# Routed experts: split weights in four buffers two blocks ahead, and a new order of steps on ScalarE and VectorE

## The chip, the cores and the metric

One core of one Trainium2 chip runs the whole kernel in one launch. The metric is the device time of a launch in microseconds (us); three runs of the kernel before gave 855.41 to 855.52, with a median of 855.51.

## The reference

The reference is one decoder layer in float32 on 128 x 64 tokens of width 128: an attention, a cross-attention against a context, and a mixture-of-experts feed-forward, each with a residual and a layer norm. The change lies in the feed-forward's routed part. Each of the 8192 tokens goes to its two best of eight experts (width 512):

```python
g = silu(einsum('td,edf->etf', flat, w1_e))
u = einsum('td,edf->etf', flat, w3_e)
out_e = einsum('etf,efd->etd', g * u, w2_e)
routed = einsum('te,etd->td', gates, out_e)      # gates: two per token are not zero
```

Eight small shared experts are added, and a last layer norm ends the layer.

## The kernel before

The program has four stages: `attention` (both attentions), `routing` (which token goes to which expert, and the first shared experts), `experts` (the routed part) and `combine` (the rest of the shared experts, the gates, the last norm). The change touches `experts` alone (lines 1143 to 1368).

`routing` has sorted the 16384 pairs of token and expert into NB = 71 blocks of BR = 256 rows, each block of one expert. `experts` walks over the blocks. All engines run the same steps: eight blocks written out, a loop of four blocks a turn (blocks 8 to 67), and the rest written out (`steps`, lines 1185 to 1193). Each engine works down its own list in order, and semaphores tie the lists together.

For block b:

- **POOL (GpSimd)**, lines 1198 to 1223, fetches the block's rows of x by two indirect DMAs of 128 rows (`gather`, line 1205) and sends the block's result to DRAM by two indirect DMAs (`scatter`, line 1213). The gathers of blocks 6 to 11 come first; then each turn is the two scatters of block b and the two gathers of block b + 8. Blocks 12 to 70 are gathered in this way, after the scatters of blocks 4 to 62. A scatter waits for `y_ok` of its block.
- **PE (TensorE)**, lines 1225 to 1281, transposes the rows two blocks ahead (line 1235) and computes g and u in two halves each. A half is six matmuls: two column groups by three products (w_hi x_hi, w_hi x_lo, w_lo x_hi; lines 1243 to 1245). Its step for block b is: g half 0, u half 0, the transposes of block b + 2, g half 1, u half 1, and then the 16 matmuls that give y of block b - 1 (line 1275). Before the step it waits for `w_hi_ok`, `w_lo_ok` and `x_lo_ok` of block b (lines 1254 to 1256); before a half of g it waits for `sg_ok` of the same half one block back, before a half of u for `h_ok` of the same half one block back; before y of block b - 1 it waits for both halves of h^T and for `y_ok` of block b - 3.
- **ACT (ScalarE)**, lines 1283 to 1327, copies the block's 1024 columns of w_hi (the expert's number is only known at run time, so the columns are copied to a fixed place, `w_high`), rounds x to its high part (`x_high`), applies silu to each half of g (`silu`, tile sg), and copies y out of PSUM (`take_y`, tile y, which then lets POOL scatter).
- **DVE (VectorE)**, lines 1329 to 1368, copies the block's columns of w_lo (`w_low`), takes the low part of x (`x_low`), and multiplies sg by u into h^T (`hidden`).

w_hi and w_lo have two buffers each, so the copies for block b + 1 are made in step b; they wait for `u_ps` (both halves of u of block b - 1). h^T has two buffers, so h^T of block b waits for y of block b - 2. ACT's order in a step, and DVE's, are:

```python
# ACT, step b
take_y(b - 2); silu(b, half 0); w_high(b + 1); silu(b, half 1); x_high(b + 2)
# DVE, step b
wait y_ps(b - 2); hidden(b, half 0); w_low(b + 1); hidden(b, half 1); x_low(b + 2)
```

Of the kernel before, what the change touches and what calls it, by code (L numbers as in the profile page):

```python
# [18 lines left out]
F32R = mybir.dt.float32r  # L19
# [3 lines left out]
ACT = mybir.ActivationFunctionType  # L23
# [4 lines left out]
P = 128  # L28
# [7 lines left out]
E, F, K = 8, 512, 2  # L36
# [1106 lines left out]
def experts(nc, sem, bank, m):  # L1143
# [6 lines left out]
    with stack:  # L1150
# [6 lines left out]
        def ring(name, shape, dt=F32, n=R):  # L1157
            return [sb(f"e_{name}{i}", shape, dt) for i in range(n)]
# [1 line left out]
        y = ring("y", [P, BT, D])  # L1160
        x_hi = ring("x_hi", [P, BR], F32R)
        x_lo = ring("x_lo", [P, BR], F32R)
        w_hi = ring("w_hi", [P, 2 * F], F32R, n=2)
        w_lo = ring("w_lo", [P, 2 * F], F32R, n=2)
        sg = ring("sg", [P, HC * BR], n=2)
        hT = ring("hT", [P, FC, BR], n=2)

        scattered = [sem(f"e_scattered{n}") for n in range(R)]
        w_hi_ok, w_lo_ok, xT_ps, x_hi_ok, x_lo_ok, g_ps, u_ps, sg_ok, h_ok, y_ps, y_ok = (
# [25 lines left out]
        def columns(w, at):  # L1195
            return w[:, :, :, :].rearrange("p e k f -> p (e k f)")[:, ds(at * (2 * F // P), 2 * F)]
# [28 lines left out]
        @block.tensor  # L1225
        def _(pe):
            at_reg = [pe.alloc_register(f"e_w2_at{n}") for n in range(2)]

            def transpose_x(b, j, r):

                if not isinstance(b, int) or b >= 2:
                    pe.wait_ge(x_lo_ok, b - 1)
                pe.wait_ge(gathered[home(b, r)], 16 * BT * turn(b, j))
                for t in range(BT):
                    last = nc.tensor.transpose(bank[6 + r % 2][:, t * P:(t + 1) * P], xg[home(b, r)][:, t, :], ident[:, :])
                last.then_inc(xT_ps, 1)

            def up(to, r, k, half):

                for i in range(HC):  # L1240
                    w = slice(k * F + (half * HC + i) * P, k * F + (half * HC + i + 1) * P)
                    at = to[:, i * BR:(i + 1) * BR]
                    nc.tensor.matmul(at, w_hi[r % 2][:, w], x_hi[r][:, :], start=True, stop=False)  # L1243
                    nc.tensor.matmul(at, w_hi[r % 2][:, w], x_lo[r][:, :], start=False, stop=False)  # L1244
                    last = nc.tensor.matmul(at, w_lo[r % 2][:, w], x_hi[r][:, :], start=False, stop=True)  # L1245
                return last

            for b in range(2):
                transpose_x(b, 0, b)

            def step(b, j, r, inner=False):
                par, other = r % 2, 1 - r % 2
                if inner or b < NB:
                    pe.wait_ge(w_hi_ok, b + 1)
                    pe.wait_ge(w_lo_ok, b + 1)
                    pe.wait_ge(x_lo_ok, b + 1)
                    for half in range(2):
                        n = b * 2 + half
                        if inner or b >= 1:
                            pe.wait_ge(sg_ok, n - 1)  # L1260
                        up(bank[half], r, 0, half).then_inc(g_ps, 1)
                        if inner or b >= 1:
                            pe.wait_ge(h_ok, n - 1)
                        up(bank[2 + half], r, 1, half).then_inc(u_ps, 1)
                        if half == 0 and (inner or b + 2 < NB):
                            transpose_x(b + 2, j + (r + 2) // R, (r + 2) % R)
                    pe.reg_load(at_reg[par], w_at[0:1, ds(b, 1)])
                if inner or 1 <= b <= NB:
                    at = pe.snap(at_reg[other], min_val=0, max_val=(E - 1) * P)
                    pe.wait_ge(h_ok, b * 2)  # L1270
                    if inner or b >= 3:
                        pe.wait_ge(y_ok, b - 2)
                    for t in range(BT):
                        for c in range(FC):
                            last = nc.tensor.matmul(bank[4 + other][:, t * D:(t + 1) * D],  # L1275
                                                    hT[other][:, c, t * P:(t + 1) * P],
                                                    w2[:, :, :].rearrange("p e f -> p (e f)")[:, ds(at * (F // P) + c * D, D)],
                                                    start=(c == 0), stop=(c == FC - 1))
                    last.then_inc(y_ps, 1)

            steps(pe, step)

        @block.scalar
        def _(act):
            at_reg = act.alloc_register("e_hi_at")

            def w_high(b, r):
                act.reg_load(at_reg, w_at[0:1, ds(b, 1)])
                at = act.snap(at_reg, min_val=0, max_val=(E - 1) * P)
                if not isinstance(b, int) or b >= 2:  # L1290
                    act.wait_ge(u_ps, b * 2 - 2)
                nc.scalar.activation(w_hi[r % 2][:, :], columns(w_hi_all, at), ACT.Copy).then_inc(w_hi_ok, 1)  # L1292

            def x_high(b, r):
                act.wait_ge(xT_ps, b + 1)
                nc.scalar.activation(x_hi[r][:, :], bank[6 + r % 2][:, 0:BR], ACT.Copy).then_inc(x_hi_ok, 1)

            def silu(n, half, first):
                act.wait_ge(g_ps, n + 1)
                if not first:  # L1300
                    act.wait_ge(h_ok, n - 1)
                nc.scalar.activation(sg[half][:, :], bank[half][:, :], ACT.Silu).then_inc(sg_ok, 1)  # L1302

            def take_y(b, j, r):
                act.wait_ge(y_ps, b + 1)
                if not isinstance(b, int) or b >= R:
                    act.wait_ge(scattered[r], 16 * BT * j)
                nc.scalar.activation(y[r][:, :, :].rearrange("p t d -> p (t d)"), bank[4 + r % 2][:, 0:BT * D],  # L1308
                                     ACT.Copy).then_inc(y_ok, 1)

            for b in range(2):
                w_high(b, b)
                x_high(b, b)

            def step(b, j, r, inner=False):
                if inner or 2 <= b <= NB + 1:
                    take_y(b - 2, j + (r - 2) // R, (r - 2) % R)
                if inner or b < NB:
                    silu(b * 2, 0, not inner and b < 1)
                if inner or 1 <= b and b + 1 < NB:  # L1320
                    w_high(b + 1, (r + 1) % R)
                if inner or b < NB:
                    silu(b * 2 + 1, 1, not inner and b < 1)
                if inner or b + 2 < NB:
                    x_high(b + 2, (r + 2) % R)

            steps(act, step)

        @block.vector
        def _(dve):  # L1330
            at_reg = dve.alloc_register("e_lo_at")

            def w_low(b, r):
                dve.reg_load(at_reg, w_at[0:1, ds(b, 1)])
                at = dve.snap(at_reg, min_val=0, max_val=(E - 1) * P)
                if not isinstance(b, int) or b >= 2:
                    dve.wait_ge(u_ps, b * 2 - 2)
                nc.vector.tensor_copy(w_lo[r % 2][:, :], columns(w_lo_all, at)).then_inc(w_lo_ok, 1)  # L1338

            def x_low(b, r):  # L1340
                dve.wait_ge(x_hi_ok, b + 1)
                nc.vector.tensor_tensor(x_lo[r][:, :], bank[6 + r % 2][:, 0:BR], x_hi[r][:, :].bitcast(F32),
                                        ALU.subtract).then_inc(x_lo_ok, 1)

            def hidden(n, half, par):
                dve.wait_ge(sg_ok, n + 1)
                dve.wait_ge(u_ps, n + 1)
                nc.vector.tensor_tensor(hT[par][:, half * HC:(half + 1) * HC, :].rearrange("p c n -> p (c n)"),  # L1348
                                        sg[half][:, :], bank[2 + half][:, :], ALU.mult).then_inc(h_ok, 1)

            for b in range(2):
                w_low(b, b)
                x_low(b, b)

            def step(b, j, r, inner=False):
                par = r % 2
                if inner or b < NB:
                    if inner or b >= 2:
                        dve.wait_ge(y_ps, b - 1)
                    hidden(b * 2, 0, par)  # L1360
                if inner or 1 <= b and b + 1 < NB:
                    w_low(b + 1, (r + 1) % R)
                if inner or b < NB:
                    hidden(b * 2 + 1, 1, par)
                if inner or b + 2 < NB:
                    x_low(b + 2, (r + 2) % R)

            steps(dve, step)


# [279 lines left out]
```

## Time and profile before

| | |
|---|---|
| median of three runs | 855.51 us |
| the profiled execution: time, span | 852.63 us, 850.9 us |
| PE busy | 713.5 us (84%) |
| DVE busy | 487.9 us (57%) |
| ACT busy | 480.2 us (56%) |
| POOL busy | 468.0 us (55%) |
| mean granted TensorE clock | 0.941 |

The span runs from the first instruction to the last of the profiled execution; the rest of its time lies around it. Matmuls are pipelined: a matmul's row starts when the engine takes it, its end is modelled, and rows follow each other every 0.12 us while each lasts 0.28. When a consumer on another engine may start is told by the consumer's own row and by what ended its idle time. In a timeline, the bracket behind a row gives the idle time of the engine before it and what ended that. "issue" there means that nothing which the profile shows was waited for; "remote" means that a semaphore ended the wait and its sender could not be named.

### The profile page before, as it was taken

Reading aid. Unit: us, or ns where it says so; the run is one execution under the profiler, and the core shown is the slowest. Engines: PE = TensorE matmul, PEld = TensorE weight load, DVE = VectorE, ACT = ScalarE, POOL = GpSimd, SP = SyncE. Lnnn points to the kernel's source line nnn. Section 1 sums busy time; section 2 is a strip of 40 time slices with the busy share of each in tenths; the row PEclk is TensorE's granted clock in tenths of the full one; section 3 lists DMA queues with packets and bytes.
Section 4 is the critical chain, followed back from the end, with each engine's and each line's share of the span. In section 5 each row is a group of like instructions: output and inputs, shape, how many; then the busy total and the mean of one; then the engine's idle time right before and its main releaser. Section 6 shows DMA issues by size and latency. Waiting matters only on the chain. (4 is left out here: it accounts for less than half of the span.)

```text
span 850.9 us, 17006 instructions
## 1 busy us (share of the span) xinstructions
PE 713.5 (84%) x5112; PEld 642.8 (76%) x5113; DVE 487.9 (57%) x1433; ACT 480.2 (56%) x1441; POOL 468.0 (55%) x473
## 2 busy tenths in 40 slices
PE   5789999864999986988888888888889888937990
PEld 3667888753888875988887887888778877936880
DVE  2799999863999743443344334334434343506997
ACT  4889999822499613544444444444444443615886
POOL 2378988852100155366666666676667666422322
PEclk8999999975999997999999999999999999978996
DMA  5457555523111411011111111111111112116653
GB/s 170 140 183 224 175 185 160 149 94 104 50 50 50 122 41 38 26 42 43 43 43 43 40 46 40 43 43 43 43 43 43 40 43 44 32 38 186 194 164 109
DMA packets 87237, 72.57 MB, mean 85 GB/s; under 512 B 10066, under 2 KB 72410, under 8 KB 87194
## 3 DMA queue, kind: packets, MB, share of 16 engines
q1 hardware_dynamic: 77808, 53.43, 21.0%
q0 software_dynamic: 9088, 18.63, 8.3%
q8 instruction: 19, 0.31, 0.2%
q14 instruction: 24, 0.20, 0.1%
q10 hardware_dynamic: 298, 0.01, 0.0%
HBM read 50.14 MB, written 21.89 MB: 85 GB/s over the span
## 5 line engine op out<-in xcount | busy, mean ns | idle before, releaser
L1348 DVE TENSOR_TENSOR e_hT<-e_sg,bank 128x512 f32<-128x512 f32 x142 | 97.7, 688 | 259.1 <-PE bank L1245 154.2
L1213 POOL DMA_INDIRECT y_rows<-e_y,dst_tab x142 | 152.4, 1073 | 106.2 <-ACT e_y L1308 73.6
L1243 PE MATMUL bank<-e_x_hi,e_w_hi 128*128 128x256 f32 x568 | 175.8, 309 | 33.3 <-issue 31.4
L1244 PE MATMUL bank<-e_x_lo,e_w_hi 128*128 128x256 f32 x568 | 164.0, 289 | 6.5 <-issue 6.2
L1245 PE MATMUL bank<-e_x_hi,e_w_lo 128*128 128x256 f32 x568 | 163.9, 289 | 5.8 <-issue 5.7
L1205 POOL DMA_INDIRECT xg<-x_rows,src_tab x130 | 129.8, 998 | 51.7 <-issue 35.7
L1302 ACT ACTIVATE e_sg<-bank 128x512 f32<-128x512 f32 x142 | 84.7, 596 | 121.3 <-PE bank L1245 68.7
L1275 PE MATMUL bank<-w,e_hT 128*128 x1136 | 141.5, 276 | 6.5 <-issue 6.5
L1243 PEld LDWEIGHTS bank<-e_x_hi,e_w_hi 128*128 128x128 f32 x568 | 111.2, 196 | 42.4 <-issue 38.8
L1275 PEld LDWEIGHTS bank<-w,e_hT 128*128 128x128 f32 x1136 | 133.8, 192 | 6.9 <-issue 5.8
L1244 PEld LDWEIGHTS bank<-e_x_lo,e_w_hi 128*128 128x128 f32 x568 | 111.3, 196 | 11.1 <-issue 10.6
L1245 PEld LDWEIGHTS bank<-e_x_hi,e_w_lo 128*128 128x128 f32 x568 | 110.9, 195 | 8.2 <-issue 8.1
L1308 ACT ACTIVATE e_y<-bank 128x256 f32<-128x256 f32 x71 | 27.2, 384 | 114.5 <-remote 59.8
L1292 ACT ACTIVATE e_w_hi<-w_hi 128x1024 fp32r x71 | 75.1, 1058 | 8.3 <-PEq L817 8.0
L907 POOL TENSOR_TENSOR r_x_lo<-r_x2T,r_x_hi 128x512 fp32r<-128x512 f32 x10 | 12.9, 1286 | 81.5 <-ACT r_x_hi L986 81.5
L1338 DVE CAST e_w_lo<-w_lo 128x1024 fp32r x71 | 49.5, 698 | 1.1 <-PEq L817 1.0
L945 PEld LDWEIGHTS bank<-w,hT 128*128 128x128 f32 x320 | 42.2, 193 | 6.5 <-issue 2.7
L945 PE MATMUL bank<-w,hT 128*128 128x128 f32 x320 | 43.6, 279 | 2.3 <-issue 1.6
L994 ACT ACTIVATE oh_code<-oh_blk,code 128x142 bf16<-128x142 bf16 x128 | 41.3, 401 | 6.2 <-DVE oh_blk L1065 6.1
L392 POOL TENSOR_TENSOR rs<-ve,minus_half 128x4 f32<-128x4 f32 x32 | 32.2, 1008 | 20.5 <-DVE ve L716 20.5
L1612 POOL TENSOR_TENSOR f_rs<-f_ve,minus_half 128x4 f32<-128x4 f32 x16 | 16.3, 1017 | 48.4 <-DVE f_ve L1577 48.4
L934 PE MATMUL bank<-r_x_hi,w_hi 128*128 128x512 f32 x80 | 36.1, 452 | 7.8 <-POOL r_x_lo L907 7.8
(170 smaller groups left out, 1549.5 us busy)
## 6 DMA issues: line engine op xcount, KB each, us to landing
yk<-y_rows SPq DMA_DIRECT2D x16, 512.0 KB, 4.3
xT_in<-in_xT_dram SPq DMA_DIRECT2D x16, 256.0 KB, 3.4
x_res<-in_x_dram SPq DMA_DIRECT2D x16, 256.0 KB, 3.7
w_in<-in_L_ffn_w_e_dram SPq DMA_DIRECT2D x16, 256.0 KB, 3.0
c_in<-in_ctx_dram SPq DMA_DIRECT2D x16, 256.0 KB, 2.9
cT_in<-in_ctxT_dram SPq DMA_DIRECT2D x16, 256.0 KB, 3.2
x_rows<-x SPq DMA_DIRECT2D x16, 256.0 KB, 2.4
x2T_cols<-x2T SPq DMA_DIRECT2D x16, 256.0 KB, 2.6
```

Source lines behind the costliest of these rows:

```text
L945: last = nc.tensor.matmul(bank[4 + par][:, t * D:(t + 1) * D], hT[par][c][:, t * P:(t + 1) * P], w2[:, SHARED, c * D:(c + 1) * D], start=( ...
L994: last = nc.scalar.activation(oh_code[i % 2][:, q, :], oh_blk[i % 2][:, q, :], ACT.Copy, scale=code[:, n:n + 1])
L1205: nc.gpsimd.indirect_dma_start(xg[home(b, b % R)][:, t, :], None, x2_rows, bass.IndirectOffsetOnAxis(src_tab[:, n:n + 1], 0)).then_inc(gat ...
L1213: nc.gpsimd.indirect_dma_start(y_rows, bass.IndirectOffsetOnAxis(dst_tab[:, n:n + 1], 0), y[b % R][:, t, :], None).then_inc(scattered[b % ...
L1243: nc.tensor.matmul(at, w_hi[r % 2][:, w], x_hi[r][:, :], start=True, stop=False)
L1244: nc.tensor.matmul(at, w_hi[r % 2][:, w], x_lo[r][:, :], start=False, stop=False)
L1245: last = nc.tensor.matmul(at, w_lo[r % 2][:, w], x_hi[r][:, :], start=False, stop=True)
L1275: last = nc.tensor.matmul(bank[4 + other][:, t * D:(t + 1) * D], hT[other][:, c, t * P:(t + 1) * P], w2[:, :, :].rearrange("p e f -> p (e ...
L1292: nc.scalar.activation(w_hi[r % 2][:, :], columns(w_hi_all, at), ACT.Copy).then_inc(w_hi_ok, 1)
L1302: nc.scalar.activation(sg[half][:, :], bank[half][:, :], ACT.Silu).then_inc(sg_ok, 1)
L1338: nc.vector.tensor_copy(w_lo[r % 2][:, :], columns(w_lo_all, at)).then_inc(w_lo_ok, 1)
L1348: nc.vector.tensor_tensor(hT[par][:, half * HC:(half + 1) * HC, :].rearrange("p c n -> p (c n)"), sg[half][:, :], bank[2 + half][:, :], AL ...
```

## The change

- w_hi and w_lo get four buffers each instead of two (16 KB more in each partition). The copies for block b + 2 are made in step b, at its beginning, and wait for u of block b - 2.
- h^T gets four buffers instead of two (8 KB more in each partition), so h^T of block b waits for y of block b - 4.
- ACT's step becomes: w_high(b + 2), silu half 0, silu half 1, x_high(b + 2), take_y(b - 2).
- DVE's step becomes: w_low(b + 2), hidden half 0, hidden half 1, x_low(b + 2).

PE's and POOL's lists stay as they are, but for the buffers' numbers.

```diff
-        w_hi = ring("w_hi", [P, 2 * F], F32R, n=2)
-        w_lo = ring("w_lo", [P, 2 * F], F32R, n=2)
+        w_hi = ring("w_hi", [P, 2 * F], F32R)
+        w_lo = ring("w_lo", [P, 2 * F], F32R)
-        hT = ring("hT", [P, FC, BR], n=2)
+        hT = ring("hT", [P, FC, BR])
...
-                if not isinstance(b, int) or b >= 2:
-                    act.wait_ge(u_ps, b * 2 - 2)
-                nc.scalar.activation(w_hi[r % 2][:, :], columns(w_hi_all, at), ACT.Copy).then_inc(w_hi_ok, 1)
+                if not isinstance(b, int) or b >= R:
+                    act.wait_ge(u_ps, b * 2 - 2 * R + 2)
+                nc.scalar.activation(w_hi[r][:, :], columns(w_hi_all, at), ACT.Copy).then_inc(w_hi_ok, 1)
...
-                if inner or 2 <= b <= NB + 1:
-                    take_y(b - 2, j + (r - 2) // R, (r - 2) % R)
+                if inner or b + 2 < NB:
+                    w_high(b + 2, (r + 2) % R)
                 if inner or b < NB:
                     silu(b * 2, 0, not inner and b < 1)
-                if inner or 1 <= b and b + 1 < NB:
-                    w_high(b + 1, (r + 1) % R)
-                if inner or b < NB:
                     silu(b * 2 + 1, 1, not inner and b < 1)
                 if inner or b + 2 < NB:
                     x_high(b + 2, (r + 2) % R)
+                if inner or 2 <= b <= NB + 1:
+                    take_y(b - 2, j + (r - 2) // R, (r - 2) % R)
...
-                par = r % 2
+                if inner or b + 2 < NB:
+                    w_low(b + 2, (r + 2) % R)
                 if inner or b < NB:
-                    if inner or b >= 2:
-                        dve.wait_ge(y_ps, b - 1)
-                    hidden(b * 2, 0, par)
-                if inner or 1 <= b and b + 1 < NB:
-                    w_low(b + 1, (r + 1) % R)
-                if inner or b < NB:
-                    hidden(b * 2 + 1, 1, par)
+                    if inner or b >= R:
+                        dve.wait_ge(y_ps, b - R + 1)
+                    hidden(b * 2, 0, r)
+                    hidden(b * 2 + 1, 1, r)
```

`w_low` changes as `w_high` does, and PE reads `w_hi[r]`, `w_lo[r]` and `hT[(r - 1) % R]` where it read the two-buffer rings.

## Rows read from the trace of the kernel before

**Rows 1.** Windows: length, busy us and instructions of PE, PEld, DVE, ACT, POOL, PEclk, DMA

```profile
345.90:365.60 19.70, 19.70 (x172) 19.70 (x172) 9.26 (x16) 11.19 (x20) 8.98 (x10) 1.00 0.09 28
...
535.00:712.00 177.00, 154.98 (x1203) 144.45 (x1204) 67.80 (x114) 78.27 (x145) 121.28 (x116) 1.00 0.16 43
```

**Rows 2.** Timeline of PE and ACT, 350.9 to 356: start, us, engine, line, operation, idle

```profile
350.96 0.37 PE L1243 MATMUL bank<-e_x_hi,e_w_hi 128*128 128x256 f32 x1
...
351.64 0.28 PE L1245 MATMUL bank<-e_x_hi,e_w_lo 128*128 128x256 f32 x1
...
355.85 0.37 PE L1243 MATMUL bank<-e_x_hi,e_w_hi 128*128 128x256 f32 x1
...
351.96 0.60 ACT L1302 ACTIVATE e_sg<-bank 128x512 f32<-128x512 f32 x1 [0.34 <-PE bank L1245]
```

**Rows 3.** Timeline of PE, 558 to 580 (same columns)

```profile
559.69 0.38 PE L1243 MATMUL bank<-e_x_hi,e_w_hi 128*128 128x256 f32 x1 [0.45 <-issue]
...
566.52 0.37 PE L1243 MATMUL bank<-e_x_hi,e_w_hi 128*128 128x256 f32 x1
...
567.21 0.28 PE L1245 MATMUL bank<-e_x_hi,e_w_lo 128*128 128x256 f32 x1
...
569.70 1.95 PE L1275 MATMUL bank<-w,e_hT 128*128 x16
571.98 0.38 PE L1243 MATMUL bank<-e_x_hi,e_w_hi 128*128 128x256 f32 x1 [0.33 <-issue]
...
574.72 0.36 PE L1243 MATMUL bank<-e_x_hi,e_w_hi 128*128 128x256 f32 x1
...
578.72 0.37 PE L1243 MATMUL bank<-e_x_hi,e_w_hi 128*128 128x256 f32 x1
```

**Rows 4.** Timeline of ACT, 559.5 to 579

```profile
568.20 0.38 ACT L1308 ACTIVATE e_y<-bank 128x256 f32<-128x256 f32 x1 [1.71 <-PE bank L1275]
569.67 0.60 ACT L1302 ACTIVATE e_sg<-bank 128x512 f32<-128x512 f32 x1 [1.09 <-PE bank L1245]
...
573.24 0.60 ACT L1302 ACTIVATE e_sg<-bank 128x512 f32<-128x512 f32 x1 [1.92 <-remote]
...
576.20 0.39 ACT L1308 ACTIVATE e_y<-bank 128x256 f32<-128x256 f32 x1 [2.09 <-remote]
576.48 0.59 ACT L1302 ACTIVATE e_sg<-bank 128x512 f32<-128x512 f32 x1
```

**Rows 5.** Timeline of DVE, 559.5 to 579

```profile
570.42 0.69 DVE L1348 TENSOR_TENSOR e_hT<-e_sg,bank 128x512 f32<-128x512 f32 x1 [3.15 <-PE bank L1245]
571.09 0.69 DVE L1338 CAST e_w_lo<-w_lo 128x1024 fp32r x1
```

**Rows 6.** Timeline of POOL, 559.5 to 579

```profile
564.57 0.99 POOL L1213 DMA_INDIRECT y_rows<-e_y,dst_tab  x1 [1.67 <-ACT e_y L1308]
...
569.90 1.00 POOL L1213 DMA_INDIRECT y_rows<-e_y,dst_tab  x1 [0.30 <-issue]
571.20 1.44 POOL L1213 DMA_INDIRECT y_rows<-e_y,dst_tab  x1 [0.30 <-issue]
...
574.23 0.96 POOL L1205 DMA_INDIRECT xg<-x_rows,src_tab  x1 [0.30 <-issue]
576.86 0.99 POOL L1213 DMA_INDIRECT y_rows<-e_y,dst_tab  x1 [1.67 <-ACT e_y L1308]
```

**Rows 7.** Page, costliest groups: count, busy, mean ns, idle before and releaser

```profile
L1348 DVE TENSOR_TENSOR e_hT<-e_sg,bank 128x512 f32<-128x512 f32 x142 | 97.7, 688 | 259.1 <-PE bank L1245 154.2
L1213 POOL DMA_INDIRECT y_rows<-e_y,dst_tab x142 | 152.4, 1073 | 106.2 <-ACT e_y L1308 73.6
L1243 PE MATMUL bank<-e_x_hi,e_w_hi 128*128 128x256 f32 x568 | 175.8, 309 | 33.3 <-issue 31.4
```

**Rows 8.** Timelines of ACT and POOL at the end of the stage

```profile
747.88 0.60 ACT L1302 ACTIVATE e_sg<-bank 128x512 f32<-128x512 f32 x1 [0.84 <-PE bank L1245]
...
754.86 0.97 POOL L1213 DMA_INDIRECT y_rows<-e_y,dst_tab  x1 [0.30 <-issue]
```

More of the change, by code:

```diff
@@ L1242, in up @@
                     at = to[:, i * BR:(i + 1) * BR]
-                    nc.tensor.matmul(at, w_hi[r % 2][:, w], x_hi[r][:, :], start=True, stop=False)
-                    nc.tensor.matmul(at, w_hi[r % 2][:, w], x_lo[r][:, :], start=False, stop=False)
-                    last = nc.tensor.matmul(at, w_lo[r % 2][:, w], x_hi[r][:, :], start=False, stop=True)
+                    nc.tensor.matmul(at, w_hi[r][:, w], x_hi[r][:, :], start=True, stop=False)
+                    nc.tensor.matmul(at, w_hi[r][:, w], x_lo[r][:, :], start=False, stop=False)
+                    last = nc.tensor.matmul(at, w_lo[r][:, w], x_hi[r][:, :], start=False, stop=True)
                 return last
@@ L1275, in step @@
                             last = nc.tensor.matmul(bank[4 + other][:, t * D:(t + 1) * D],
-                                                    hT[other][:, c, t * P:(t + 1) * P],
+                                                    hT[(r - 1) % R][:, c, t * P:(t + 1) * P],
                                                     w2[:, :, :].rearrange("p e f -> p (e f)")[:, ds(at * (F // P) + c * D, D)],
@@ L1335, in w_low @@
                 at = dve.snap(at_reg, min_val=0, max_val=(E - 1) * P)
-                if not isinstance(b, int) or b >= 2:
-                    dve.wait_ge(u_ps, b * 2 - 2)
-                nc.vector.tensor_copy(w_lo[r % 2][:, :], columns(w_lo_all, at)).then_inc(w_lo_ok, 1)
+                if not isinstance(b, int) or b >= R:
+                    dve.wait_ge(u_ps, b * 2 - 2 * R + 2)
+                nc.vector.tensor_copy(w_lo[r][:, :], columns(w_lo_all, at)).then_inc(w_lo_ok, 1)
             def x_low(b, r):
@@ L1343, in x_low, with hidden @@
                                         ALU.subtract).then_inc(x_lo_ok, 1)
-            def hidden(n, half, par):
+            def hidden(n, half, r):
                 dve.wait_ge(sg_ok, n + 1)
                 dve.wait_ge(u_ps, n + 1)
-                nc.vector.tensor_tensor(hT[par][:, half * HC:(half + 1) * HC, :].rearrange("p c n -> p (c n)"),
+                nc.vector.tensor_tensor(hT[r][:, half * HC:(half + 1) * HC, :].rearrange("p c n -> p (c n)"),
                                         sg[half][:, :], bank[2 + half][:, :], ALU.mult).then_inc(h_ok, 1)
```

## The prediction

> **What bounds the kernel now.** I read first the windows, to see which engine fills which stretch of the expert stage. In 345.9 to 365.6 PE is busy all the time and POOL under half of it; in 535 to 712 PE has dropped to 88% and POOL has risen to 69%, at the same full granted clock (1.00, the 2.4 GHz level) [rows 1]. So the clock is not what separates the two. In the first stretch POOL only scatters; from the scatter of block 4 to that of block 62, 59 blocks, it also gathers.
>
> Second, the timeline of PE. While POOL only scatters, a block starts 4.89 us after the one before (350.96 to 355.85) [rows 2]. In the late stretch two blocks take 12.29 us (559.69 to 571.98, and 12.20 from 566.52 to 578.72), 6.14 us each [rows 3]. The loss is 59 x (6.14 - 4.89) = 74 us. PE's own work is the same in both, so I ask what it waits for.
>
> Third, ACT beside PE. In the good stretch silu starts 0.32 us after the last matmul of its half began (351.64, 351.96) [rows 2]. In the late stretch that matmul began at 567.21 and silu at 569.67, 2.46 us later, with ACT idle and the wait ended by PE [rows 3, 4]. The y whose sixteen matmuls stand at 569.70 to 571.65 is taken at 576.20, 4.55 us after they ended [rows 3, 4]. The records say when PE took the matmuls in; ACT's rows say when their results were released. In this stage results are released late.
>
> Fourth, POOL. It works eight indirect DMAs back to back, 564.57 to 575.19 (10.62 us), then idles 1.67 us for e_y [rows 6]. The release at 576.20 comes 1.01 us after the last of the eight ended [rows 4, 6]. So the picture is a knot: results come late while POOL is issuing gathers and scatters without a break, POOL stops when the y it needs isn't out, results then come at once, and the next two blocks begin. What makes the delay no row tells; I take it as given and unchanged.
>
> **Part 1: weights two blocks ahead.** The work is the same: 71 copies on each engine. The new waits, for u of block b - 2, are over long before (silu of block b - 1 already stands behind it on ACT), so nothing queues behind them. What goes is PE's wait at a block's start: the w_lo copy ran 571.09 to 571.78 and PE began 0.20 later, after 0.33 us idle [rows 3, 5]. All idle time before line 1243, block starts and other places together, is 33.3 us [rows 7]; this is the most that can be gained. The least is 0, since a wait is only taken away. In the block shown it gains nothing: at 571.98 PE has g half 1, u half 1 and y outstanding (6 + 6 + 16 = 28 matmuls that were issued and not released), and its g half 1 of 574.72 needs the silu that began at 573.24 [rows 3, 4]. Starting 0.33 us sooner only moves the wait there. I keep 10 us, the share that may come through where PE's gaps are longer than this one; it is a choice nearer to the row shown than to the bound.
>
> The Trainium skill ("TensorE: Matmul & The Clock Gate", the table at its head) gives TensorE a queue of 64 entries. By that rule the 28 matmuls with their 28 weight loads nearly fill it, the term would be near 0, and the sum 10 us higher.
>
> **Part 2: h^T in four buffers.** What goes is DVE's wait for y of block b - 2. h^T's idle time is ended by u (154.2 of 259.1 us) [rows 7], and u of block b comes after y of block b - 2 in PE's order. So this wait never ends last: 0. The cover is PE's order, which stays.
>
> **Part 3: silu and h^T without a copy between.** When both halves of g come out together, the second silu moves up by about the copy between them, and the second h^T by the w_lo copy, 0.69 us [rows 5]. In the late stretch the halves come apart (569.67, 573.24) and the copies lie in the hole [rows 4]. 0.
>
> **Part 4: y is taken last.** Before, y of block b - 2 was taken first in ACT's step b; now two silus and x_high stand ahead of it. In PE's order y of b - 2 is released before g of block b, so POOL now gets its y four releases later (g, u, the transposes, g). Who waits for take_y: POOL's scatter, the gathers queued behind it, and PE's y of block b + 1, which has a whole step of slack. At 576.20 the releases come together, so the move costs the ACT time between: two silus of 0.60 and x_high, which like e_y has 256 columns (0.38), 1.58 us end to end and about 1.4 with their overlap (e_y and the silu behind it start 0.28 apart) [rows 4]. Such a wait stands once in two blocks, about 29 times in 59 blocks: 29 x 1.4 = 41 us at most in this pattern. At least 0: POOL isn't the bound while PE gains in a longer pause what it loses under POOL. (Two blocks in 12.29 us with 1.67 us of pause at 4.89 a block mean 10.62 us at 6.40 a block; a longer pause is run at 4.89, and POOL then has more blocks in hand before it stops again.) A worse end: the scatter of 569.90 had its y since 568.20 and didn't wait [rows 4, 6]; now it stands behind the silu of 573.24. If every block gets a pause (1.01 + 1.4 + 0.67 us from release to scatter, about 3 us) after 5.3 us of POOL work, a block takes 8.3 us: 59 x 2.16 = 127 us. I take half of 41, 20 us: the pauses get longer, and part of it is given back. The nearest row, the pause of 1.67 us, is mostly dead time (1.01 us passes before anything is released), which speaks against giving all back.
>
> At the stage's end the scatter of block 68 stands behind the silu of 747.88: 747.88 + 0.50 + 0.38 + 0.3 = 749.1, and six DMAs of about 1.27 us each end near 756.5 instead of 755.83 [rows 8]: +0.6 us. No DMA is added, and the buffers of y (four) and of xg keep their distances.
>
> **Sum.** 852.6 (profiled execution: span 850.9 and 1.7 around it) - 10 + 0 + 0 + 20 + 0.6 = 863.2. The median of the runs is 2.9 above the profiled execution (855.51 against 852.63), so the forecast is 866.0, rounded.
>
> **Rivals.**
> (a) Faster: the start wait decides. Place: PE before a block's first matmul; price: up to 33.3 us [rows 7], so 822 to 853, most likely about 840. It decides if PE can go on issuing at that point, that is if less is outstanding than at 571.98. For it: the start follows the copy by 0.20 us. Against: the next group's wait [rows 3, 4].
> (b) Faster: the w_lo copy leaves POOL's way. Beside the copy of 571.09 a scatter took 1.44 us, others 0.99 to 1.00 [rows 5, 6]. If the copy moves into POOL's pause, up to 0.44 us per copy: 59 x 0.3 = 18 us with the milder cases, so 838. Against: the copy now follows x_low, about 1.6 us after the releases, when POOL's scatter has begun again.
> The Trainium skill ("SBUF — State Buffer", "Two separate sides") says that a copy of fp32 within SBUF on VectorE locks GpSimd out of a shared port, so that it can't write descriptors. The 1.44 us agrees.
> (c) No difference: all pauses are given back and the start wait moves on: 854 to 857.
> (d) Much slower: every block gets a pause, part of the 127 us: over 892.
> (e) The late release ends with the change, since its cause is among the moved steps: up to 74 us, 781.
> That the copies aren't early after all I leave out: their waits are on work two blocks back.
>
> **How the numbers follow.** Forecast, slower by 2 to 36 us: 0.47. (a) 0.28, (b) 0.05, (c) 0.11, (d) 0.06, (e) 0.03. About 0.2%, 1.7 us, is what a measurement of this kernel tells from no change. Faster: (a) + (b) + (e) = 0.36; same 0.11; slower 0.47 + 0.06 = 0.53. The range goes from 836, which takes in (b) and most of (a), to 892, where (d) begins; outside are (d), (e) and the far end of (a), some 0.17. Slower cases hold most of the chance; their own range is 858 to 892.
>
> **What would show each step.** Part 1: the idle time before line 1243 falls well under 33 us; if it stays with less of it at block starts, the wait has moved on. Part 4: e_y follows x_high, and POOL's idle time before line 1213 (106.2 us, 73.6 of it for e_y [rows 7]) grows by 20 us or more; if it doesn't, my main term is wrong. Blocks in the late stretch take about 6.3 us instead of 6.14. Silu is still released 2 us and more after its matmuls there. If blocks come every 5.3 us with POOL never idle, (a) or (e) holds and the forecast has the wrong sign.

## The result, and the profile after

The changed kernel takes 879.06 us (median of 10 runs, 874.15 to 885.48) beside 855.42 us (10 runs) for the kernel before: a ratio of 1.0291, 95% interval 1.0262 to 1.032. It is slower: 2.91% of 855.42 are 24.9 us (the two medians differ by 23.6), where the forecast had 10.5. The profiled execution took 878.23 us (span 876.4, mean granted clock 0.91).

The window that answers to the second of [rows 1] (length, busy us and instructions of PE, PEld, DVE, ACT, POOL, PEclk, DMA):

```profile
535.00:712.00 177.00, 152.16 (x1121) 146.02 (x1120) 60.96 (x105) 69.04 (x132) 108.52 (x108) 0.92 0.14 40
```

In the same 177 us PE and POOL both get through 7% fewer instructions (1121 for 1203, 108 for 116). Neither is busier; both wait more. PE's rows also last longer: the granted clock of the window is 0.92 where it was 1.00, and over the launch PE's busy time goes from 713.5 to 734.3 us for the same 5112 instructions. The groups of the page that answer to [rows 7] (count, busy, mean ns, idle before and what ended it):

```profile
L1302 ACT ACTIVATE e_sg<-bank 128x512 f32<-128x512 f32 x142 | 83.2, 600 | 267.3 <-remote 168.3
L1213 POOL DMA_INDIRECT y_rows<-e_y,dst_tab x142 | 145.0, 1021 | 147.2 <-ACT e_y L1308 114.8
L1275 PE MATMUL bank<-w,e_hT 128*128 x1136 | 162.3, 292 | 34.5 <-issue 33.6
L1243 PE MATMUL bank<-e_x_hi,e_w_hi 128*128 128x256 f32 x568 | 180.9, 319 | 10.5 <-issue 8.9
```

The wait of POOL for e_y has grown from 73.6 to 114.8 us, by 41.2. PE's idle time before line 1243 has fallen from 33.3 to 10.5, as the earlier copies should make it; but before line 1275, the y matmuls, it stands at 34.5, where the page of before had 6.5:

```profile
L1275 PE MATMUL bank<-w,e_hT 128*128 x1136 | 141.5, 276 | 6.5 <-issue 6.5
```

Over lines 1243, 1244, 1245 and 1275 PE waits 58.1 us where it waited 52.1. That the first wait turned into the second does not follow; the experiments tell which move each belongs to. The scatters got shorter (1021 ns for 1073, 7.4 us over 142).

Two blocks of POOL after, to read beside [rows 6] (start, us, engine, line, operation, idle and what ended it):

```profile
560.72 1.00 POOL L1213 DMA_INDIRECT y_rows<-e_y,dst_tab  x1 [2.85 <-ACT e_y L1308]
...
569.80 0.96 POOL L1205 DMA_INDIRECT xg<-x_rows,src_tab  x1 [0.30 <-issue]
574.18 1.05 POOL L1213 DMA_INDIRECT y_rows<-e_y,dst_tab  x1 [3.41 <-ACT e_y L1308]
```

The same stretch of ACT, beside [rows 4]:

```profile
564.84 1.07 ACT L1292 ACTIVATE e_w_hi<-w_hi 128x1024 fp32r x1
572.26 1.09 ACT L1302 ACTIVATE e_sg<-bank 128x512 f32<-128x512 f32 x2 [6.35 <-remote]
573.23 0.39 ACT L1296 ACTIVATE e_x_hi<-bank 128x256 fp32r<-128x256 f32 x1
573.49 0.41 ACT L1308 ACTIVATE e_y<-bank 128x256 f32<-128x256 f32 x1
```

And PE:

```profile
566.71 0.36 PE L1243 MATMUL bank<-e_x_hi,e_w_hi 128*128 128x256 f32 x1
...
569.76 0.28 PE L1245 MATMUL bank<-e_x_hi,e_w_lo 128*128 128x256 f32 x1
570.65 1.00 PE L1275 MATMUL bank<-w,e_hT 128*128 x5 [0.60 <-issue]
572.12 1.47 PE L1275 MATMUL bank<-w,e_hT 128*128 x11 [0.47 <-issue]
```

POOL issues eight indirect DMAs back to back and ends at 570.76. ACT has been idle since 565.91. At 572.26, 1.50 us after POOL went quiet, both halves of g come out at once; then two silus and x_high run, and only 1.23 us later y is taken. The first of these silus needs the six matmuls that PE took in from 566.71 to 567.38, nearly 5 us earlier. PE meanwhile has stopped in the middle of y: from 566.71 to its halt it took in 31 matmuls (26 to 569.76, then 5), and it goes on at 572.12 with the release. The cycle is 13.46 us per two blocks (560.72 to 574.18) where it was 12.29.

### The profile page after: what moved, and what is told of

It reads as the page before. It is cut to its first block and busy times, and to the rows that moved or that the text cites. A ratio compares the mean times of both kernels' runs of the same rounds, so it can differ in the third digit from the quotient of the medians.

```text
span 876.4 us, 17032 instructions
## 1 busy us (share of the span) xinstructions
PE 734.3 (84%) x5112; PEld 666.7 (76%) x5113; DVE 482.2 (55%) x1433; ACT 471.8 (54%) x1441; POOL 460.7 (53%) x473
## 5 line engine op out<-in xcount | busy, mean ns | idle before, releaser
L1213 POOL DMA_INDIRECT y_rows<-e_y,dst_tab x142 | 145.0, 1021 | 147.2 <-ACT e_y L1308 114.8
L1275 PE MATMUL bank<-w,e_hT 128*128 x1136 | 162.3, 292 | 34.5 <-issue 33.6
L1243 PE MATMUL bank<-e_x_hi,e_w_hi 128*128 128x256 f32 x568 | 180.9, 319 | 10.5 <-issue 8.9
L1275 PEld LDWEIGHTS bank<-w,e_hT 128*128 128x128 f32 x1136 | 149.6, 205 | 41.0 <-issue 40.6
L1245 PE MATMUL bank<-e_x_hi,e_w_lo 128*128 128x256 f32 x568 | 168.0, 296 | 7.1 <-issue 7.1
L1244 PE MATMUL bank<-e_x_lo,e_w_hi 128*128 128x256 f32 x568 | 167.7, 295 | 6.0 <-issue 5.8
L1205 POOL DMA_INDIRECT xg<-x_rows,src_tab x130 | 129.5, 996 | 44.4 <-issue 39.3
L1245 PEld LDWEIGHTS bank<-e_x_hi,e_w_lo 128*128 128x128 f32 x568 | 115.6, 203 | 12.0 <-issue 12.0
L1243 PEld LDWEIGHTS bank<-e_x_hi,e_w_hi 128*128 128x128 f32 x568 | 116.1, 204 | 10.5 <-issue 7.9
L1244 PEld LDWEIGHTS bank<-e_x_lo,e_w_hi 128*128 128x128 f32 x568 | 116.3, 205 | 9.9 <-issue 9.9
L1292 ACT ACTIVATE e_w_hi<-w_hi 128x1024 fp32r x71 | 76.2, 1073 | 8.7 <-PEq L817 8.7
L568 ACT ACTIVATE ev<-bank,kvbias 128x64 f32<-128x64 f32 x128 | 38.2, 327 | 7.2 <-DVE kvbias L669 7.0
```

The source lines that it names most:

```text
L1205: nc.gpsimd.indirect_dma_start(xg[home(b, b % R)][:, t, :], None, x2_rows, bass.IndirectOffsetOnAxis(src_tab[:, n:n + 1], 0)).then_inc(gat ...
L1213: nc.gpsimd.indirect_dma_start(y_rows, bass.IndirectOffsetOnAxis(dst_tab[:, n:n + 1], 0), y[b % R][:, t, :], None).then_inc(scattered[b % ...
L1243: nc.tensor.matmul(at, w_hi[r][:, w], x_hi[r][:, :], start=True, stop=False)
L1244: nc.tensor.matmul(at, w_hi[r][:, w], x_lo[r][:, :], start=False, stop=False)
L1245: last = nc.tensor.matmul(at, w_lo[r][:, w], x_hi[r][:, :], start=False, stop=True)
L1292: nc.scalar.activation(w_hi[r][:, :], columns(w_hi_all, at), ACT.Copy).then_inc(w_hi_ok, 1)
```

## Experiments

**What is compared.** Each experiment shares its chip and its runs of the kernel before, whose median was 860.7 us for e1, e2, e5 and e6, 860.6 for e3, e7, e8 and e12, 853.1 for e13 and e14, and 853.6 for e15 and e16; the ratios carry over, the absolute times do not. Theory: while POOL issues four indirect DMAs per block, PE's results come out late, and those still held at the end of a run of DMAs come out when POOL pauses, so the pause holds all that ACT does between that release and take_y. Rivals: the copies or h^T's buffers do the harm, or every block now waits.

**y first again (e1).** The kernel after, with take_y back at the head of ACT's step.

```diff
+                take_y(b - 2, ...)
                 w_high(b + 2); silu half 0; silu half 1; x_high(b + 2)
-                take_y(b - 2, ...)
```

> The changed kernel with take_y put back to the head of ACT's step; copies two blocks ahead, four buffers and the rest of the order stay. Theory P (the place of take_y made POOL's pauses longer, and nothing was given back): the whole loss goes, 848 to 858 us, POOL's idle time before line 1213 back from 147 to about 106 us. Rival W (the early copies, or where they now fall beside POOL, made the loss): stays at 870 to 880 us.

857.57 us, ratio 0.9966 (0.9945 to 0.9988). The whole loss goes, and the rest of the change together gains 0.34%. POOL's idle time before line 1213 is 117.2 us, down from 147.2 but not to the 106 that was expected. ACT's rows show what is gone:

```profile
559.29 0.39 ACT L1308 ACTIVATE e_y<-bank 128x256 f32<-128x256 f32 x1 [3.63 <-remote]
```

and POOL's scatter that waited for it:

```profile
556.76 0.96 POOL L1205 DMA_INDIRECT xg<-x_rows,src_tab  x1 [0.30 <-issue]
559.95 0.99 POOL L1213 DMA_INDIRECT y_rows<-e_y,dst_tab  x1 [2.23 <-ACT e_y L1308]
```

The release is again about 1.5 us behind POOL's last gather (557.72 to 559.29), but y is the first thing taken: a pause of 2.23 us instead of 3.41, and 1.18 is nearly the 1.23 that stood ahead of y.

**y last alone (e2).** The kernel before, with take_y moved behind x_high and nothing else.

```diff
-                take_y(b - 2, ...)
                 silu half 0; w_high(b + 1); silu half 1; x_high(b + 2)
+                take_y(b - 2, ...)
```

> The kernel before with nothing but take_y moved to the end of ACT's step. Theory P: 875 to 890 us, POOL idle before line 1213 about 147 us. Rival W: 853 to 860 us.

904.47 us, ratio 1.051 (1.0466 to 1.0553): worse than the change as a whole and than the 875 to 890 us expected; POOL's idle time before line 1213 is 171.7 us, not 147. So the earlier copies, which e2 lacks, aren't what loses. PE idles 44.5 us before line 1275 here, with the copies in their old place, and 5.2 in e1, which has the early ones: this wait comes with y's place. ACT, then POOL:

```profile
574.98 0.60 ACT L1302 ACTIVATE e_sg<-bank 128x512 f32<-128x512 f32 x1 [8.42 <-remote]
575.56 1.06 ACT L1292 ACTIVATE e_w_hi<-w_hi 128x1024 fp32r x1
576.52 0.58 ACT L1302 ACTIVATE e_sg<-bank 128x512 f32<-128x512 f32 x1
577.00 0.38 ACT L1296 ACTIVATE e_x_hi<-bank 128x256 fp32r<-128x256 f32 x1
577.26 0.39 ACT L1308 ACTIVATE e_y<-bank 128x256 f32<-128x256 f32 x1
```

```profile
572.57 0.96 POOL L1205 DMA_INDIRECT xg<-x_rows,src_tab  x1 [0.30 <-issue]
577.93 0.99 POOL L1213 DMA_INDIRECT y_rows<-e_y,dst_tab  x1 [4.39 <-ACT e_y L1308]
```

Now 2.28 us of ACT stand ahead of y, and the pause is 4.39. The copy of w_hi, 1 us, is the difference from the kernel after.

**The copy between the silus (e7).** The kernel after, with w_high back between the two silus.

```diff
-                w_high(b + 2); silu half 0; silu half 1
+                silu half 0; w_high(b + 2); silu half 1
```

> The changed kernel with ACT's copy of w_hi put back between the two silus; take_y stays last. If each of POOL's pauses is as long as the ACT work that stands between the late release and take_y, the copy adds its 0.95 us to each of about 29 pauses: 27 us more than the changed kernel, 900 to 912 us, near the kernel of before with take_y last (ratio 1.051). If the order of copy and silu doesn't matter and the early copies are what divides those two: 876 to 884 us.

911.42 us, ratio 1.0564 (1.0505 to 1.0623). The order without the copy is worth 2.7% here, but only because y stands last.

**y in the middle (e14).** The kernel after, with take_y between the silus.

```diff
                 w_high(b + 2); silu half 0
+                take_y(b - 2, ...)
                 silu half 1; x_high(b + 2)
-                take_y(b - 2, ...)
```

> The kernel after, with one move: ACT takes y between the two silus (w_high, silu half 0, take_y, silu half 1, x_high) instead of last. Theory 1 (what stands between the release and take_y is added to the pause, and nothing of it is given back): one silu stands ahead, about 0.55 us, in 29 pauses: 16 us above the kernel with y taken first (857.6 beside 860.7 of the kernel before), so 870 to 876 beside a kernel before of 860.6, ratio 1.010 to 1.018; POOL's pause about 2.5 us in two blocks. Theory 2 (only the first place is good, since anything ahead of take_y makes POOL miss its moment): as the kernel after, ratio about 1.029. Theory 3 (only the wait on u's part of the step counts, that is x_high and the second silu): as with y first, ratio 0.997.

865.32 us beside 853.05, ratio 1.0143 (1.0095 to 1.0192), as theory 1 has it. The loss grows with the time ahead of y, not with the place as such.

**The copies alone (e3).** The kernel before, with the copies two blocks ahead into four buffers, in their old places.

```diff
-                    w_high(b + 1, (r + 1) % R)
+                    w_high(b + 2, (r + 2) % R)
```

> The kernel before with the copies made two blocks ahead into four buffers and nothing else: take_y first, the copies still between the two halves, h^T in two buffers. If PE's wait at a block's start was worth something: 10 to 25 us less (835 to 850 us). If the wait only moves on to the next group, as the rows of before suggested: within 5 us of the kernel before, and the idle time before line 1243 falls while that of other matmul lines rises.

857.64 us, ratio 0.9971 (0.9954 to 0.9988): 2.5 us. PE's groups (idle before as the last field):

```profile
L1243 PE MATMUL bank<-e_x_hi,e_w_hi 128*128 128x256 f32 x568 | 177.3, 312 | 14.7 <-issue 12.4 <-DVE e_x_lo L1342 1.4 <-DVE e_hT L1348 0.5
L1244 PE MATMUL bank<-e_x_lo,e_w_hi 128*128 128x256 f32 x568 | 165.4, 291 | 11.8 <-issue 11.2
L1275 PE MATMUL bank<-w,e_hT 128*128 x1136 | 148.7, 283 | 8.9 <-issue 8.3
```

Line 1243 lost 18.6 of its 33.3 us of idle time; the other lines of PE gained 15.4 of that (line 1244 from 6.5 to 11.8, 1245 from 5.8 to 11.0, 1275 from 6.5 to 8.9, and the transposes of line 1235 from 2.2 to 4.7). The wait moved on.

**h^T in two buffers (e8).** The kernel after, with two buffers of h^T and the wait for y of block b - 2.

```diff
-        hT = ring("hT", [P, FC, BR])
+        hT = ring("hT", [P, FC, BR], n=2)
```

> The changed kernel with h^T back in two buffers, and DVE's wait for y of block b - 2. If that wait never ends last: no difference to the changed kernel, 876 to 884 us. If the two further buffers let PE run on: 885 us or more.

886.5 us beside 860.6, ratio 1.0298 (1.0262 to 1.0333) beside 1.0291 for the change: no difference. (The 885 us of the second theory were reckoned beside 855.) With y last, the two further buffers do nothing.

The pauses of POOL between e_y of block 4 and of block 62, counted in each trace (idle over 0.45 us), with the ACT time that stands from release to take_y:

| kernel | ahead of y, us | pauses | mean, us | ratio |
|---|---|---|---|---|
| before | 0 | 38 | 1.48 | 1 |
| e3 | 0 | 44 | 1.49 | 0.9971 |
| e1 | 0 | 46 | 1.58 | 0.9966 |
| e14 | 0.50 | 32 | 2.18 | 1.0143 |
| after | 1.23 | 33 | 2.72 | 1.0291 |
| e2 | 2.28 | 35 | 3.15 | 1.051 |
| e7 | 2.28 | 31 | 3.99 | 1.0564 |

These pauses are of two kinds. Of the 38 of the kernel before, 28 stand ahead of a scatter, which waits for e_y, and 10 ahead of a gather, which waits for PE's transposes; in the kernel after, all 33 stand ahead of a scatter.

**What delays the results: SP's DMAs in place of POOL's (e5, e6).** In e5 the scatters are plain stores by SP, in e6 the gathers are plain loads by SP.

```diff
-                scatter(b)
+        # SP: sp.wait_ge(y_ok, b + 1); sp.dma_start(y_rows[...], y[b % R][:, t, :])
```

> The kernel before with the scatters replaced by plain stores of whole blocks to consecutive rows, issued by SP (the result then lies in the wrong rows); POOL only gathers. If the late release comes from gathers and scatters back to back on POOL, blocks go to about 4.9 us and the time to about 785 us. If POOL's gathers alone delay the release, blocks take 5.3 us or more (815 us or more), and silu in the late stretch still starts over 1 us after its last matmul began.

> The kernel before with the gathers of blocks 8 to 70 replaced by plain loads of consecutive rows, issued by SP (other rows than the reference's); POOL only scatters. If POOL's gathers are needed for the late release, all blocks take about 4.9 us as in the stretch with scatters alone: 74 us less, about 780 us, silu 0.3 us after its last matmul. If rows arriving in SBUF by any DMA delay the release, blocks stay near 6.1 us and the time near 850 us.

773.13 us, ratio 0.8984 (0.8928 to 0.904), and 768.89 us, ratio 0.8935 (0.8878 to 0.8992). In both, the 58 blocks from e_y of block 4 to that of block 62 take 283.1 us, 4.88 each, and PE doesn't idle in them. Two indirect DMAs per block delay nothing there, whichever two.

**Each block scattered twice (e12).** As e6, with POOL's two scatters done a second time, into a spare array.

```diff
+                    nc.gpsimd.indirect_dma_start(y_twice, ..., y[b % R][:, t, :], None)
```

> The kernel of the SP loads (no gathers of blocks 8 to 70 on POOL, other rows than the reference's), and POOL scatters every block twice, the second time to another array: four indirect DMAs a block as before, all of them scatters. If any four indirect DMAs back to back delay the release: blocks near 6.1 us, 845 to 870 us. If gathers among them are needed: POOL's own 5.2 us a block bounds, 785 to 810 us, and silu starts 0.3 us after its last matmul.

889.41 us, ratio 1.0341 (1.0284 to 1.0399), worse than any theory had it: 6.5 us a block. So the gathers are nothing special; four scatters do the same.

**POOL busy with something else (e15), and plain DMAs by POOL (e16).** e15 is e6 with two memsets in the place of two gathers. e16 is the kernel before with POOL's gathers of blocks 12 to 70 made plain.

```diff
+                    nc.gpsimd.memset(rest[:, :], 0.0)      # e15, twice per block
-                    nc.gpsimd.indirect_dma_start(xg[...], None, x2_rows, ...)
+                    nc.gpsimd.dma_start(xg[...], x2_rows[ds(n % 64 * P, P), :])      # e16
```

> The kernel with the gathers of blocks 8 to 70 as plain loads by SP (other rows of x, so the numbers are of other tokens), and two memsets of 128x1152 on POOL, about 1 us each and waited for, after each scatter that had gathers behind it: POOL is as busy as in the kernel before, but with two indirect DMAs per block instead of four. Theory 1 (what delays PE's results is the number of indirect DMAs that POOL issues): the results come on time, a block takes 4.9 to 5.3 us, total 770 to 800 us. Theory 2 (any work of POOL back to back delays them): blocks of 6.1 us and more, total 845 to 880 us. Theory 3 (only a POOL that is the bound matters, because its scatter then lags behind the y buffers): between, about 5.3 us a block and PE idle at y.

> The kernel before with the gathers of blocks 12 to 70 as plain DMAs issued by POOL itself (other rows of x, so the numbers are of other tokens); the scatters stay indirect. Four DMAs of POOL per block as before, two of them plain. Theory 1 (the number of indirect DMAs per block decides): on time, 770 to 800 us. Theory 2 (any four DMAs that POOL issues back to back per block, or that go through its queue): blocks near 6 us, 840 to 870 us, with the pauses of the kernel before.

765.7 us, ratio 0.8981 (0.894 to 0.9022), and 779.77 us, ratio 0.9146 (0.9109 to 0.9183). POOL in e15:

```profile
541.26 2.19 POOL L1225 MEMSET e_rest<- 128x1152 f32 x2
543.73 0.97 POOL L1215 DMA_INDIRECT y_rows<-e_y,dst_tab  x1 [0.28 <-POOL e_rest L1225]
545.01 1.13 POOL L1215 DMA_INDIRECT y_rows<-e_y,dst_tab  x1 [0.30 <-issue]
```

and in e16:

```profile
541.28 1.16 POOL L1206 DMA_DIRECT2D xg<-x_rows  x2
543.76 1.02 POOL L1217 DMA_INDIRECT y_rows<-e_y,dst_tab  x1 [1.31 <-ACT e_y L1312]
545.08 1.01 POOL L1217 DMA_INDIRECT y_rows<-e_y,dst_tab  x1 [0.30 <-issue]
```

The windows, of e15 and then of e16 (columns as above):

```profile
500.00:600.00 100.00, 100.00 (x863) 100.00 (x862) 49.49 (x83) 58.36 (x103) 86.88 (x83) 1.00 0.18 54
```

```profile
500.00:600.00 100.00, 100.00 (x862) 100.00 (x862) 49.06 (x82) 59.69 (x103) 65.69 (x83) 1.00 0.17 53
```

In e15 POOL hardly rests (86.88 us busy in 100), and in e16 it issues four DMAs per block, as before; PE is busy all the time in both. Neither a busy POOL nor its DMAs as such hold the results back.

One rival is left by these: a POOL that is itself the bound. Four indirect DMAs take it 5.2 us, more than PE's 4.88 for a block, while in e15 its work just fills the 4.88 (541.26 to 546.14) and in e16 it waits for e_y in every block. The start of the stage in the kernel before answers it. There POOL issues twelve gathers in a row, with no scatter among them, for blocks that PE does not need yet:

```profile
320.79 0.94 POOL L1205 DMA_INDIRECT xg<-x_rows,src_tab  x1 [5.05 <-SPq L1150]
...
334.60 0.95 POOL L1205 DMA_INDIRECT xg<-x_rows,src_tab  x1 [0.30 <-issue]
```

The last matmul of block 1's second half of g, and the silu that needs it:

```profile
329.87 0.28 PE L1245 MATMUL bank<-e_x_hi,e_w_lo 128*128 128x256 f32 x1
337.87 0.60 ACT L1302 ACTIVATE e_sg<-bank 128x512 f32<-128x512 f32 x1 [2.83 <-remote]
```

The silu starts 8.0 us after its matmul, 2.3 us after POOL's last gather. In e5 and e16, with the same twelve gathers, it is 8.6 and 7.9 us; in e6 and e15, where POOL issues four gathers there, 0.32. So a long enough run of indirect DMAs delays PE's results by itself, also where nothing waits for POOL.

**Breaks between the pairs (e13).** The kernel before, with a memset of 0.17 us after each pair of DMAs.

```diff
                 scatter(b)
+                memset(rest)
                 gather(b + 2 * R)
+                memset(rest)
```

> The kernel before, with a small memset on POOL (128x64, own tile, waited for) after each pair of indirect DMAs of the turns that scatter and gather; nothing is left out. Theory 1 (results come out late while POOL issues more than two indirect DMAs in a row, so a break between pairs lets them out): PE's results come out at the breaks, POOL's pause of 1.7 us shrinks or goes, and a block takes 5.3 us plus the two memsets: ratio 0.97 to 1.00. Theory 2 (it is the number of indirect DMAs per block that delays, and a break of a fraction of a us changes nothing): the memsets only lengthen POOL's run, ratio 1.00 to 1.06, pauses in the same places. Theory 3 (any work of POOL of this kind delays the release): as theory 2.

863.42 us, ratio 1.0122 (1.0084 to 1.016), as theory 2: POOL still runs eight DMAs and then waits, 1.94 and 1.97 us at 556.84 and 569.61. More silus come on time (27 of the 102 of blocks 12 to 62 start within 0.5 us of their last matmul's start, 2 in the kernel before), but so short a break makes no block shorter.

## Why the prediction was right in its direction and wrong in its size

- **Sign and place: right.** y taken last lengthens POOL's wait for e_y, and this decides. e1 shows it: that one move carries the whole loss. "POOL's idle time before line 1213 grows by 20 us or more" came as 41.0 (106.2 to 147.2).
- **Part 4, the main term: too small.** I had 20 us, half of 41. By e1 against the change it is (1.0291 - 0.9966) x 855.4 = 27.8 us. The step that failed is the halving, by "a longer pause is run at 4.89, and POOL then has more blocks in hand". PE does run in the pause once the results are out, from 572.12 to POOL's start at 574.18; but POOL had no more in hand by it. It stopped ahead of a scatter 33 times where it had stopped 28 times, for 2.72 us where it had been 1.64. POOL's own time adds up: 41.0 us more of idle time before line 1213, 7.3 less before the gathers of line 1205 (51.7 to 44.4; the waits for the transposes went), 7.4 less in the scatters themselves. That leaves 26.3, and the span grew by 25.5. So on POOL's account 14.7 of 41.0 came back, not half. The bound of 41 came out by luck: 29 pauses of 1.4 us were reckoned, and 33 of 1.23 make the same. 27.8 us for 1.23 us ahead of y is as if it stood 23 times in the path; e2 gives 43.6 / 2.28 = 19 times, e14 (1.0143 - 0.9966) x 855.4 / 0.50 = 30, with intervals wide enough that I don't read a curve into these. A slip without weight: the y of PE that waits for take_y of block b - 2 is that of block b, not b + 1.
- **Part 1, the start wait: too large.** I had -10, it is -2.5 (e3): the second step that failed. The reason given for taking little, that the wait would move on, is what happened: in e3 15.4 of the 18.6 us that line 1243 lost stand before PE's other lines. The 10 us were a choice above what the row showed. The 34.5 us before line 1275 in the kernel after are not this wait, as e1 and e2 show, but PE halts there too: after 26 and again after 31 matmuls, 52 and 62 instructions with their weight loads. The Trainium skill ("TensorE: Matmul & The Clock Gate", the table at its head) gives TensorE a queue of 64 entries. The halts of 52 and 62 lie near that, though no row tells whether the y matmuls ahead of them were out by then; the value that the rule gave for the term, near 0, was nearer than mine.
- **Part 2: right at 0** (e8, with y last). **Part 3: right at 0 with y first**, since e1 and e3 differ by 0.05%. With y last it isn't 0: e7 shows that putting the copy back costs another 23 us. Parts 3 and 4 belong together, and the diff made both; priced in that order nothing is missing from the sum.
- **The tail: +0.6 us was forecast, none is seen.** From e_y of block 62 to the last e_y it took 34.0 us after, 36.7 before.
- **The sum.** -2.9 for all but y's place (e1) and +27.8 for that place give 24.9. Both large terms were off in the same direction, by 7 and 8 us.
- **Rivals.** (a) fell with Part 1: the start wait is worth 2.5 us. (c) had that wait right and fell with Part 4. (b) was partly seen: the scatters got 52 ns shorter each, 7 us of POOL's time; but e1, whose scatters are shorter still (988 ns), gains 2.9 us in all. (d): POOL did not pause at every block, but 33 times. (e): the release is no sooner, 1.50 us behind POOL's last DMA where it was 1.01.

Left open: how much of the 27.8 us comes through PE's clock. The granted clock fell from 1.00 to 0.92 in the late stretch, and PE was busy 20.8 us longer over the launch. The clock alone doesn't order the kernels: e14 has 0.91 there and a mean of 0.90 to 0.92 over its runs, like after's 0.90 to 0.92, and loses half as much. Nor is it known why the results come late; the runs show only with what.

## What to carry to other kernels

When one engine's pause is what lets another's results out, every step between the release and the step that ends the pause is paid again and again: here the loss was 55% (e2) to 94% (e14) of its length times the number of pauses. So the step for which the pausing engine waits goes first: y first with the earlier copies (e1) is with e3, from which it can't be told apart, the fastest of the kernels that do the whole work, 0.34% under the kernel before. Before a longer pause is counted as time given back, look whether the pausing engine will pause less often for it: here PE ran in the pause, and POOL stopped for e_y no less often. And a wait with another one close behind it is worth little: taking it away moves it (e3).

## What the runs showed of the hardware

With four indirect DMAs per block on POOL, a block took 6.1 to 6.6 us (before, e12, after), and silu of blocks 12 to 62 started up to 5.0 us (before) and 7.4 us (e12, after) after its last matmul was taken in, where 0.32 to 0.4 is the time without delay. What was still held when POOL paused came out 1.0 to 1.6 us behind its last DMA in the rows shown of the late stretch; but results also came out late while POOL was at work. Of the silus that ACT had idled for and that came over 0.6 us behind their matmul, 7 of 56 fell into a pause in the kernel before, 27 of 41 after. Twelve gathers in a row delayed a result by 8.0 us with no scatter in play. With two indirect DMAs per block, whether gathers or scatters, beside SP's plain DMAs (e5, e6), beside two plain DMAs of POOL (e16) or beside memsets that kept POOL busy (e15), a block took 4.88 us and the clock stayed at 1.00 in 500 to 600. The plain DMAs of POOL are also cheaper on the engine: two took 1.16 us, two indirect ones 2.3. The rows of PE's matmuls don't show when a result is out; those of its consumers do.
